# A mixture-of-experts stage that runs its experts on routed tokens instead of on all tokens

### What does this kernel compute?

```python
x = x + _L0_xattn_ref(_layernorm(x, axis=-1), ctx_2048, ...)
x = x + _L0_ffn_ref(_layernorm(x, axis=-1), ...)
...
logits = flat @ router_w.T + router_b
topk_vals, topk_idx = jax.lax.top_k(logits, TOP_K)      # TOP_K = 2
topk_w = jax.nn.softmax(topk_vals, axis=-1)
for e in range(n_exp):                                  # n_exp = 8
    cw = jnp.sum(jnp.where(topk_idx == e, topk_w, 0.0), axis=-1)
    y = jax.nn.gelu(flat @ w1[e].T + b1[e], approximate=False)
    y = y @ w2[e].T + b2[e]
    out = out + y * cw[:, None]
out = out.reshape(b, s, h) + hidden_states
return _layernorm(out, ln_w, ln_b)
```

### What was edited?

The first three batches (768 tokens) are routed: for each expert a region of 768 rows in DRAM; each token's row is scattered by an indirect DMA of GpSimd to the next free row (slot) of its two experts. Each expert then runs on the first 256 rows of its region (8 tiles). Five more tiles of 256 rows (overflow) are given at run time to experts with more than 256 or 512 tokens; their split weights (1 MB: 128 partitions x 2048 values of 4 bytes) are copied within the on-chip memory by a DMA at a dynamic address. The five run whether needed or not. Results go back to DRAM and are gathered per token by indirect DMA. The fourth batch (256 tokens) runs densely through all eight experts. So there are 21 steps of 256 tokens. All eight experts' split weights stay resident, in the memory of attention's weights and inputs. Both scratch areas (7680 rows of 512 bytes each) are filled with zeros beforehand. Norms and routing of the early batches move into attention's batches 2 and 3.

```diff
+SL = N
+ROUTED = 6
+REGION = ROUTED * P
+OVER = 5
+SLOTS = E * REGION + (OVER + 1) * SL
+SPARSE = E + OVER
+ALLT = SPARSE + E
+SPLITS = 3
...
+            def load_weights(o):
+                if o >= 3:
+                    sp.wait_ge(w2_done, E + o - 2)
+                sp.dma_start(Wdrow[o % 3][:, None, :].bitcast(F32), Wrow[:, bass.ds(experts[o], 1), :]).then_inc(wd_ld[o % 3], 16)
+            def store_tile(i, row):
+                sp.wait_ge(yt_sb, i + 1)
+                sp.dma_start(ys[row, :].rearrange("(h p) n -> p h n", p=P),
+                             ytok[:, i % 2, :].rearrange("p (h n) -> p h n", h=2)).then_inc(ys_st[i % 2], 16)
...
+            sp.wait_ge(zero_ok, 1)
+            for scratch, cleared in ((xs, xs_zero), (ys, ys_zero)):
+                sp.dma_start(scratch.rearrange("(p r) n -> p r n", p=P),
+                             zero[:, None, :].to_broadcast([P, SLOTS // P, DIM])).then_inc(cleared, 16)
+            for e in range(SPLITS, SPLITS + 2):
+                sp.wait_ge(wsplit, 4 * (e - SPLITS + 1))
+                load_expert(e)
+            sp.wait_ge(s_done, UNITS * B)
+            sp.wait_ge(scattered, 16 * 2 * ROUTED)
+            first_rows = [slice(e * REGION, e * REGION + SL) for e in range(E)]
+            for e in range(E):
+                load_tile(e, first_rows[e])
+            sp.wait_ge(tab_ok, 1)
+            experts = [sp.value_load(tab[0:1, 0, o:o + 1], min_val=0, max_val=E - 1) for o in range(OVER)]
+            starts = [sp.value_load(tab[0:1, 1, o:o + 1], min_val=0, max_val=SLOTS - SL) for o in range(OVER)]
+            over_rows = [bass.ds(starts[o], SL) for o in range(OVER)]
...
+            for o in range(OVER):
+                load_tile(E + o, over_rows[o])
+                sp.dma_start(bd[:, o, 0:FC], cols_sb[:, bass.ds(experts[o] * FC, FC)]).then_inc(bd_ld[o], 16)
+                sp.dma_start(bd[:, o, FC:BC], cols_sb[:, bass.ds(experts[o] + E * FC, 1)]).then_inc(bd_ld[o], 16)
+            for e in range(SPLITS + 2, E):
+                sp.wait_ge(wsplit, 4 * (e - SPLITS + 1))
+                load_expert(e)
+            sp.wait_ge(ys_zero, 16)
+            for i in range(6):
+                store_tile(i, first_rows[i])
...
+            sp.wait_ge(wsplit, 4 * E)
+            load_weights(0)
+            load_weights(1)
+            load_weights(2)
+            store_tile(6, first_rows[6])
+            store_tile(7, first_rows[7])
+            sp.wait_ge(cwT_ok, 1)
+            sp.dma_start(cw_dram, cwT[:, :]).then_inc(cw_st, 16)
+            sp.wait_ge(cw_st, 16)
+            sp.dma_start(cwB, cw_dram.rearrange("e n -> (e n)")[None, :].to_broadcast([P, E * SL])).then_inc(cwB_ok, 16)
+            for o in range(OVER):
+                if o + 3 < OVER:
+                    load_weights(o + 3)
+                store_tile(E + o, over_rows[o])
...
+            def scatter(g):
+                pool.wait_ge(slot_ok, g + 1)
+                for t in GROUPS[g]:
+                    for k in range(2):
+                        pool.indirect_dma_start(out=xs, out_offset=bass.IndirectOffsetOnAxis(ap=slot[:, k, t:t + 1], axis=0),
+                                                in_=xn2[:, t, :], in_offset=None).then_inc(scattered, 16)
+            def gather(n):
+                for t in ENDS[n]:
+                    for k in range(2):
+                        pool.indirect_dma_start(out=yg[:, k, t, :], out_offset=None, in_=ys,
+                                                in_offset=bass.IndirectOffsetOnAxis(ap=slot[:, k, t:t + 1], axis=0)).then_inc(yg_ld[n], 16)
...
+                            split(0, (0,))
+                        elif p == 2:
+                            tail_power(1, 0)
+                            gap(0)
+                            split(0, (1,))
+                        elif p == 3:
+                            tail_power(1, 1)
+                            pool.wait_ge(xs_zero, 16)
+                            scatter(0)
+                        elif p == 4:
+                            split(1, (0,))
+                        elif p == 5:
+                            split(1, (1,))
+                        elif p == 6:
+                            gap(1)
+                            split(2, (0,))
+                        elif p == 7:
+                            scatter(1)
+                            split(2, (1,))
...
+            split(3)
             tail_power(2, 0)
+            split(4)
             tail_power(2, 1)
+            split(5)
+            pool.wait_ge(v_mm, VP * B)
+            split(6)
+            split(7)
             pool.wait_ge(x1_ok, len(GROUPS))
             pool.wait_ge(xn2_ok, len(GROUPS))
             pool.tensor_tensor(x_sb[:], x1[:], l2b[:, None, :].to_broadcast([P, TILES, DIM]), ALU.add).then_inc(xb_ok, 1)
+            gap(2)
+            for s in range(2):
+                pool.wait_ge(ys_st[s], 16 * ((SPARSE + 1 - s) // 2))
+            for n in range(3):
+                gather(n)
+                add_up(n)
+            for n in range(3):
+                add_up(3 + n)
+                power(ENDS[n], NORMS + 2 * len(GROUPS) + n + 1)
+            add_up(6)
+            power(ENDS[3], NORMS + 2 * len(GROUPS) + 4)
...
+            def gelus(i):
+                if overflow(i):
+                    act.wait_ge(bd_ld[i - E], 32)
                 for f in range(FC):
+                    act.wait_ge(w1_done, FC * i + f + 1)
+                    if i >= 2 and f % 2 == 0:
+                        act.wait_ge(h_lo, 2 * (i - 2) + f // 2 + 1)
+                    act.activation(Hf[:, i % 2, f * SL:(f + 1) * SL], Hb[f][:, 0:SL], ACT.Gelu,
+                                   bias=column(i, f)).then_inc(gelu_done, 1)
+                    if not sparse(i) and f % 2:
+                        if f == 1:
+                            act.wait_ge(w2_done, i - 1)
+                        act.wait_ge(gelu_done, FC * i + f + 1)
+                        half = slice((f - 1) * SL, (f + 1) * SL)
+                        act.activation(Hs[:, 0, i % 2, half], Hf[:, i % 2, half], ACT.Copy).then_inc(h_hi_act, 1)
+            def expert_output(i):
+                act.wait_ge(w2_done, i + 1)
+                if i >= 2:
+                    act.wait_ge(ye_mm, i - 1)
+                act.activation(tmp[:, i % 2, :], Yb[i % 2], ACT.Identity, bias=column(i, FC)).then_inc(ye_sb, 1)
+            def token_output(i):
+                act.wait_ge(ye_mm, i + 1)
+                if i >= 2:
+                    act.wait_ge(ys_st[i % 2], 16 * (i // 2))
+                act.activation(ytok[:, i % 2, :], Rb[:, 0:SL], ACT.Copy).then_inc(yt_sb, 1)
...
+            for i in range(ALLT):
+                if i + 1 < ALLT:
+                    gelus(i + 1)
+                if i + 2 < SPARSE:
+                    tile_hi(i + 2)
+                if i == 3:
+                    input_transposed(2, Rb)
+                if sparse(i):
+                    expert_output(i)
+                if 0 < i <= SPARSE:
+                    token_output(i - 1)
...
+            def positions(g, bank):
+                pe.wait_ge(route_ok, 8)
+                pe.wait_ge(hot_ok, g + 1)
+                ts = GROUPS[g]
+                n = len(ts)
+                pe.matmul(bank[:, 0:n * E], before[:, :], hot[:, ts[0]:ts[-1] + 1, :].rearrange("p t e -> p (t e)"),
...
+                pe.wait_ge(xg_ld[i], 16)
+                if i:
+                    pe.wait_ge(xg_lo, i)
+                for h in range(2):
+                    last = pe.transpose(Ob[:, h * P:(h + 1) * P], xg[:, i, h, :].bitcast(F32), ident[:, :])
+                last.then_inc(xg_mm, 1)
...
+            def up(i):
+                if overflow(i):
+                    pe.wait_ge(wd_ld[(i - E) % 3], 16 * ((i - E) // 3 + 1))
+                elif sparse(i):
+                    pe.wait_ge(wsplit, 4 * i + 2)
+                if sparse(i):
+                    pe.wait_ge(xg_lo, i + 1)
                 for f in range(FC):
...
+            def tokens_out(i):
+                pe.wait_ge(ye_sb, i + 1)
+                for h in range(2):
+                    last = pe.transpose(Rb[:, h * P:(h + 1) * P], tmp[:, i % 2, h * P:(h + 1) * P], ident[:, :])
+                last.then_inc(ye_mm, 1)
...
+            for i in range(ALLT):
+                if i + 1 < ALLT:
+                    up(i + 1)
+                if i + 2 < SPARSE:
+                    tile_transposed(i + 2)
+                if i == 3:
+                    pe.wait_ge(yt_sb, 2)
+                    input_transposed(2, Rb)
+                elif i == 5:
+                    pe.wait_ge(yt_sb, 4)
+                    logits(2, Rb)
+                elif i == 8:
+                    pe.wait_ge(yt_sb, 7)
+                    gates_transposed(Rb)
+                down(i)
+                if 0 < i <= SPARSE:
+                    if i == 1:
+                        pe.wait_ge(yo_ok, 3)
+                    elif i == 3:
+                        pe.wait_ge(xn2T_lo, 3)
```

(221 more changed lines are left out.)

623 lines of the change are left out of this document (322 added, 301 removed).

### What does the profiler show before the change?

One profiled execution on the slowest core, in us unless ns is written; L12 is line 12 of the kernel. 1 busy time (PEld: TensorE's weight loads), 2 busy tenths in 40 slices (PEclk: granted clock), 3 DMA queues, 4 the chain that ended last, 5 costly groups with the idle time before them and its releaser, 6 DMA issues.

```text
span 317.5 us, 6177 instructions
## 1 busy us (share of the span) xinstructions
PE 288.4 (91%) x1940; PEld 231.1 (73%) x1940; DVE 245.8 (77%) x585; ACT 210.7 (66%) x549; POOL 132.2 (42%) x199
## 2 busy tenths in 40 slices
PE   7777899999999999999999987899899989999970
PEld 6675787778877878777877764778677768888850
DVE  3899678777477867478674568787878999999987
ACT  3535686877477876678784577457679668788920
POOL 2563657442424534235332847430156345235011
PEclk9977999999999999999999999979999999999996
DMA  7900210000000000000000020202032313411211
GB/s 225 378 34 1 86 49 0 3 2 0 2 0 0 0 0 0 0 0 0 0 0 2 0 66 2 68 1 68 0 79 92 102 51 113 132 33 38 68 28 66
DMA packets 7762, 14.21 MB, mean 45 GB/s; under 512 B 944, under 2 KB 1968, under 8 KB 7744
## 3 DMA queue, kind: packets, MB, share of 16 engines
q1 hardware_dynamic: 7456, 13.67, 13.1%
q10 hardware_dynamic: 288, 0.32, 0.3%
HBM read 13.43 MB, written 0.56 MB: 44 GB/s over the span
## 4 chain that ended last, share of the span: by engine, by line
PE 54%; DVE 24%; issue 9%; ACT 8%; POOL 2%; DMA 1%; SPq 1%; DVEq 1%; ACTq 0%; POOLq 0%
PE Rb L598 19%; PE Ob L651 9%; PE Tb L638 8%; DVE QK L937 8%; PE S L626 7%; PE S L598 4%; ACT V L568 3%; DVE tmp L1229 3%; PE Tb L864 2%; ACT Pr L454 2%; DVE QK L1219 2%; DVE wk_s L937 1%; DVE NVB L1053 1%; PE Ob L598 1%; POOL Pr L307 1%
## 5 line engine op out<-in xcount | busy, mean ns | idle before, releaser
L307 POOL TENSOR_SCALAR Pr<-Pr,rden 128x256 f32<-128x256 f32 x128 | 59.2, 482 | 92.5 <-DVE rden L1029 92.5
L454 ACT ACTIVATE Pr<-S,nm 128x256 f32<-128x256 f32 x128 | 58.8, 479 | 0.0
L568 ACT ACTIVATE V<-S,cols_sb 128x512 f32<-128x512 f32 x64 | 43.2, 676 | 18.0 <-DVE QK L937 9.2
L937 DVE TENSOR_TENSOR QK<-V,QK 128x512 fp32r<-128x512 f32 x64 | 49.0, 800 | 7.2 <-ACT QK L574 6.8
L598 PE MATMUL S<-xn2T,wk_s 128*128 128x512 f32 x192 | 48.7, 403 | 0.3 <-ACT V L568 0.3
L864 PE MATMUL Tb<-QK,wk_s 128*128 128x512 f32 x180 | 44.4, 393 | 3.2 <-DVE QK L937 3.2
L598 PEld LDWEIGHTS S<-xn2T,wk_s 128*128 128x128 f32 x192 | 36.7, 194 | 9.0 <-ACT V L568 1.2
L864 PEld LDWEIGHTS Tb<-QK,wk_s 128*128 128x128 f32 x180 | 33.3, 188 | 12.0 <-DVE QK L937 2.9
L1017 DVE TENSOR_REDUCE mx<-S 128x4 f32<-128x1024 f32 x32 | 39.1, 1222 | 2.2 <-PE S L626 0.8
L574 ACT ACTIVATE QK<-V 128x512 fp32r<-128x512 f32 x56 | 35.4, 633 | 2.8
L638 PE MATMUL Tb<-ident,Pr 128*128 128x128 f32 x256 | 33.6, 274 | 3.4 <-POOL Pr L307 3.4
(11 more groups left out here) (167 smaller groups left out, 454.0 us busy)
## 6 DMA issues: line engine op xcount, KB each, us to landing
Wraw<-in_w_t SPq DMA_DIRECT2D x16, 256.0 KB, 3.6
Pr<-cw_scratch SPq DMA_DIRECT2D x16, 256.0 KB, 3.2
Wraw<-in_wv SPq DMA_DIRECT2D x2, 512.0 KB, 8.6
PT<-in_wk SPq DMA_DIRECT2D x1, 768.0 KB, 6.7
acc<-in_wout SPq DMA_DIRECT2D x1, 512.0 KB, 10.0
V<-in_wq SPq DMA_DIRECT2D x1, 384.0 KB, 5.0
x_sb<-in_x SPq DMA_DIRECT2D x1, 384.0 KB, 7.1
yT<-in_ctx_t SPq DMA_DIRECT2D x1, 384.0 KB, 8.1
```

The lines of the kernel that those rows point to most:

```text
L307: last = pool.tensor_scalar(Pr[:, p % 2, h, q, :], Pr[:, p % 2, h, q, :], rden[:, p % 4, h * QT + q:h * QT + q + 1], 1.0, ALU.mult, ALU.mult)
L454: last = act.activation(Pr[:, p % 2, h, q, :], S[:, p % 2, h, q * M:(q + 1) * M], ACT.Exp, bias=nm[:, p % 4, i:i + 1], scale=SCALE, accum_ ...
L568: act.activation(Hf[:, f, :], Hb[f], ACT.Gelu, bias=b1_sb[:, bass.ds(2 * FC * k + place(k, i)[0] * FC + f, 1)]).then_inc(gelu_done, 1)
L937: return dve.tensor_tensor(dst, full, hi.bitcast(F32), ALU.subtract)
```

### How long did it take before?

| what | value |
|---|---|
| device time, median of 3 runs (lowest to highest) | 319.72 us (319.24 to 320.8) |
| span of the profiled execution | 317.5 us, 6177 instructions |
| PE (TensorE matmul) busy | 288.4 us, 91% |
| DVE (VectorE) busy | 245.8 us, 77% |
| ACT (ScalarE) busy | 210.7 us, 66% |
| POOL (GpSimd) busy | 132.2 us, 42% |
| DMA | 14.21 MB, mean 45 GB/s |

### What was expected?

PE and DVE together were taken to bound the expert steps. The sum was 319.7 - 21 (steps) + 5 (routing) + 6 (scatter and load) + 3 (stalls) = 313, leaned to 311 us for overlapping waits, range 294 to 331.

### Did it help?

New time over old: 1.161, so slower.

The change made the kernel slower: 371.69 us (median of 4 runs, 369.95 to 373.15) against 319.48 us for the kernel before beside it, a ratio of 1.161 (95% interval 1.156 to 1.166). The profiled execution has a span of 368.8 us against 317.5. All times and ratios here are of runs in the faster of the core's two states; one run of 341.52 us, of the kernel that prepares a routed tile first, was in the slower one and is left out.

A forecast was written before the change was run, and what follows sets the result against it.

The forecast's parts named there:

- Routing costs 5 us in the last attention batch: Last attention batch: logits, top two, positions, slots, twelve scatters and one more expert split on POOL there add 5 us.
- 21 steps at 3.6 us are 76 us, 21 less: Expert stage: 21 steps of 256 tokens at 3.6 us take 76 us against 97, a gain of 21 us.
- Three microseconds of stalls for the weight copies: Overflow tiles: waiting for weight copies of 1 MB each, behind POOL's splits of five experts, costs 3 us.
- Six microseconds for the second scatter and the first load: Between slots and first expert matmul: second scatter, its landing and the first tile's load add 6 us.
- The end stays: After the last gate, from 305.80 us on in the kernel before: this stretch keeps its length.
- The way to the other side: POOL's in-order queue: 24 indirect transfers holding it 2 us or more cost some 50 us, giving 330 us; slower overall 0.27.

### Why was the prediction wrong?

The forecast was 311 us (294 to 331), faster; the kernel took 371.7 us against 319.5. **The main cause** has two parts, each measured by taking it out. First, in-order queues of GpSimd and SyncE that hold what the matmuls wait for: with scatters and gathers as plain copies off GpSimd and the 1 MB weight copies of the overflow tiles issued early, the time fell from 371.7 to 343.0 us. Second, routing work in the two last attention batches (norms, transposes, logits, top two and slots of the routed tokens): with it left out on top of these three repairs, the time fell to 317.7 us, and the last projection started at 200.4 us instead of 224.2. (The kernel before, with its last projection at 202.7 us, had a part of this work there too, so some of the 25 us are not added work.) And behind both stands a saving that never came: even in that last kernel the expert steps took 103.0 us, against 99.5 in the kernel before.

- **"Routing costs 5 us in the last attention batch."** This is the step that failed most. Attention lost 28.5 us, 12.4 of it in batch 2 (its projection ended at 168.9 us before and 181.3 after) and 16.1 in batch 3. Of this the scatters held 6.5 us: with them off GpSimd the last projection started that much earlier. I had read the free time of DVE and GpSimd as room, and had looked at a stretch in batch 3 only. The end of batch 2 and the last batch, in the kernel before (first two rows) and after (last two; stretch, PE busy with its count, PEld, DVE, ACT, POOL, granted clock, DMA):

```profile
125.00:168.90 43.90, 43.39 (x362) 35.01 (x360) 29.50 (x74) 30.22 (x101) 17.69 (x38) 1.00 0.00 0
168.90:202.66 33.76, 28.96 (x218) 20.00 (x218) 21.88 (x72) 21.71 (x70) 18.87 (x31) 1.00 0.07 19
...
125.00:181.30 56.30, 50.51 (x390) 40.20 (x389) 36.05 (x110) 31.86 (x104) 19.66 (x40) 0.94 0.00 1
181.30:231.16 49.86, 35.52 (x239) 26.36 (x236) 24.36 (x109) 21.32 (x70) 30.95 (x44) 0.83 0.10 33
```

  In batch 2 PE was busy for 43.4 of 43.9 us: there was no room. The 28.5 us are 14.8 in which PE stood idle more than before and 13.7 in which it was busy more. Of the 13.7, some 6.4 are no added work: attention's own transposes of the probabilities, its products with V and its scores took 50.2 us in place of 43.8 for the same 384 matmuls, at the lower clock. The forecast had no term for that. The rest, some 7 us, is about what the small matmuls of the routing add. The idle time is where the added work is a chain across engines (statistics, power on GpSimd, normalization, transposes, logits, top two, positions, slots) and PE waits in its order: 8.6 us behind the scatters, 4.6 behind the normalization in batch 2. Moving a part of that work one pair and one batch later gained nothing (344.0 against 343.0 us).
- **"21 steps at 3.6 us are 76 us, 21 less."** They took 120.3 us against 99.5. The busy times were near: a dense step ran at 3.0 us. But an undisturbed routed step took 4.2, since DVE made the next tile's low part only after the four wide operations of this one, and 3.3 once that order was turned (some 5 us of the time). The first eight steps took 49.9 us, 6.2 each, with PE waiting 5.8 us for the first weight copy, 5.5 for splits and 5.2 for the last batch's input and logits on DVE, which ran slower beside the splits. No run took the splits out, so what they alone cost stays open.
- **"Three microseconds of stalls for the weight copies."** PE waited 14.0 us, plus two restarts at half clock. The size of a copy was not the matter: in SyncE's queue the first stood behind the store of the sixth tile's result, and the fourth behind the gates' way through DRAM. With the order alone changed the waits for copies fell to 0.7 us, and the time by 8.4.
- **"Six microseconds for the second scatter and the first load."** Right in kind; the way from the last projection to the first expert step was 4.8 us longer than before.
- **"The end stays."** It became 2.9 us shorter. But the combinations ahead of it had no term in the sum: twelve gathers on GpSimd between the sums that DVE waits for, and then DVE's own norms, set the last steps 8.1, 7.5 and 5.4 us apart instead of 3.0. Taking the gathers off GpSimd gave 6.6 us; the last two gaps were then 5.4 each, from DVE's own work.
- **The way to the other side,** indirect transfers that hold GpSimd for 2 us or more, giving 330 us, named the right queue at too high a price: a transfer held it for 1.26 us. Even so PE waited 8.6 us behind the eight ahead of one scale, and all twelve off GpSimd gave 11.5 us. It was one hold of several, and the time went far past that 330 us without a hold of 2 us.

With queues repaired and no routing work in attention the kernel took 317.7 us, beside 321.7 for the kernel before in those runs. So in the stage that it was to shorten the cut of a third of the expert work gained nothing: by the traces, padded overflow tiles, transposes in and out, waits for splits and the combinations took what it saved, though no run priced each of them. The turned order of the tile's preparation, worth some 5 us, was not in that kernel; the two together were not run. What also stays open is how much of attention's loss would remain if the same routing work were placed so that PE waits for none of it.

### What carries over to other kernels?

Before work is moved into an earlier stage, read which engine is full there and whether the work is a chain across engines: where a full engine waits for each link in its order, free time on the other engines is no room. Give each queue's instructions in the order in which their inputs are ready, not in the order of the algorithm; one that waits holds all behind it, and after a long wait the matmuls run at half clock for a while. Cost a cut in work by the pace of the narrower step with its dependencies, and count the padding.

### What did the runs show of the hardware?

- An indirect DMA of 128 rows of 512 bytes held GpSimd for 0.95 us mostly (up to 1.25), 1.26 us from one to the next, for scatters and gathers alike.
- SyncE took about 0.65 us on the mean from one small DMA to the next, even for 0.5 KB, so that fifteen loads for the overflow tiles kept it from 248.6 to 258.4 us and expert weights waited behind them.
- A copy of 1 MB within on-chip memory landed 4.59 us after its issue when it was the first of three, and 8.55 us after it when it followed the gates' broadcast of 1 MB.
- Zero fills of 7.5 MB under attention cost nothing that can be seen: from 60 to 80 us PE was busy for 20.00 of 20 us while 277 GB/s were moved.
- A DVE subtraction of 128x512 values took 0.69 us with GpSimd idle and 1.63 us beside a split of weights on GpSimd.
